# GpSimd's six row scatters of a tile, split into three and three over two rounds

## The diff under test

`scatter` becomes two stages. `scatter_first` keeps the three waits and starts the first three of the six DMAs; it now runs at lag 3, in the round in which DVE writes the tile's destinations. `scatter_rest` starts the other three at lag 4, one round later, without waits of its own. In a round POOL now runs: the power, the last three scatters of one tile, the first three of the next tile, and the end of the tile before both. The scatters' line is L1080 in the changed kernel; `scatter_end` and the stages behind it stand seven lines lower.

```diff
-            def scatter(k, u):
+            def scatter_slots(u, slots):
+                for j in slots:
+                    pool.indirect_dma_start(listd, bass.IndirectOffsetOnAxis(ap=dest[u][:, j:j + 1], axis=0),
+                                            row[u][:], None).then_inc(sem(f"scatter{u}"), 16)
+
+            def scatter_first(k, u):
                 t = 4 * k + u
-                if isinstance(t, int) and t == NT - 3:
-                    pair_rstd(NT, NT % 2)
                 pool.wait_ge(*ev("ln2_done", t))
                 pool.wait_ge(*ev("dest_done", t))
                 pool.wait_ge(*ev("tope_done", t))
                 settle(pool)
-                for j in range(K):
-                    pool.indirect_dma_start(listd, bass.IndirectOffsetOnAxis(ap=dest[u][:, j:j + 1], axis=0),
-                                            row[u][:], None).then_inc(sem(f"scatter{u}"), 16)
+                scatter_slots(u, range(K // 2))
+
+            def scatter_rest(k, u):
+                t = 4 * k + u
+                if isinstance(t, int) and t == NT - 3:
+                    pair_rstd(NT, NT % 2)
+                scatter_slots(u, range(K // 2, K))
...
-            tiles(pool, [(1, pair), (4, scatter), (5, scatter_end)], ways=4)
+            tiles(pool, [(1, pair), (4, scatter_rest), (3, scatter_first), (5, scatter_end)], ways=4)
```

## What the kernel has to compute

```python
x = layernorm(x + self_attention(x))                  # 16 heads, causal, ALiBi
x = layernorm(x + W * GroupNorm(cross_attention) @ wo_w)   # W = relu(x @ wg_w)

def ffn(x):                                           # 64 experts, 6 per token
    probs = softmax(x @ gate_w.T)
    topk_w, topk_idx = top_k(probs, 6)
    topk_w = topk_w / sum(topk_w)
    y = experts(x)                                    # silu(x @ w1.T) @ w2.T, inner width 176
    routed = einsum('teh,te->th', y, combine(topk_w, topk_idx))
    g, u = split(x @ shared_gate_up.T)                # inner width 352
    return routed + (silu(g) * u) @ shared_down.T

x = layernorm(x + ffn(x))
```

## Baseline

| | |
|---|---|
| median of 3 runs | 1321.03 us (1317.83, 1321.03, 1321.12) |
| profiled execution, own time | 1330.07 us |
| its span in the trace | 1328.2 us |
| busy share of the span | PE 75%, DVE 60%, POOL 42%, ACT 32% |
| POOL, row scatters L1087 | 192 instructions, 187.5 us |
| POOL, powers L1072 | 33 instructions, 23.6 us |
| mean granted PE clock of the span | 0.884 of full speed |

### One profiled run, no edit

One profiled execution on the slowest core, in us unless ns is written; L12 is line 12 of the kernel. 1 busy time (PEld: TensorE's weight loads), 2 busy tenths in 40 slices (PEclk: granted clock), 3 DMA queues, 4 the chain that ended last, 5 costly groups with the idle time before them and its releaser, 6 DMA issues.

```text
span 1328.2 us, 32577 instructions
## 1 busy us (share of the span) xinstructions
PE 993.3 (75%) x9046; PEld 836.9 (63%) x9046; DVE 792.7 (60%) x2513; ACT 419.9 (32%) x1061; POOL 556.5 (42%) x747
## 2 busy tenths in 40 slices
PE   6999999977787877777765888988889889883000
PEld 5788878766676766667653676777667667662000
DVE  6777777765545545555546445555555456553996
ACT  3555555533333333333320122222222222221121
POOL 0222222221555555555562344544554446444554
PEclk9999999998998898998885988899999899987555
DMA  8555555521222222222233545555665566544994
GB/s 256 161 179 180 180 180 180 176 81 33 75 82 76 75 79 78 74 82 74 75 126 97 165 132 176 181 161 181 187 203 164 173 190 197 167 132 161 297 307 162
DMA packets 136187, 197.10 MB, mean 148 GB/s; under 512 B 18397, under 2 KB 111062, under 8 KB 136152
## 3 DMA queue, kind: packets, MB, share of 16 engines
q1 hardware_dynamic: 70376, 106.16, 26.1%
q0 software_dynamic: 20032, 51.55, 10.7%
q10 hardware_dynamic: 45744, 38.96, 10.4%
HBM read 105.76 MB, written 95.03 MB: 151 GB/s over the span
## 4 chain that ended last, share of the span: by engine, by line
PE 56%; issue 11%; another core or an unknown queue 10%; DVE 10%; ACT 6%; ACTq 2%; DMA 2%; DVEq 1%; POOL 1%; SPq 0%; POOLq 0%
PE psum L778 8%; PE psum L801 7%; PE psum L556 5%; PE psum L735 4%; PE psum L782 4%; PE psum L795 4%; PE psum L811 3%; PE psum L746 3%; PE psum L615 3%; PE psum L569 2%; PE psum L545 2%; PE psum L580 2%; PE psum L594 1%; ACT arena L868 1%
## 5 line engine op out<-in xcount | busy, mean ns | idle before, releaser
L1105 POOL DMA_INDIRECT expert_results<-arena,udest x224 | 234.6, 1047 | 270.1 <-issue 241.5
L1087 POOL DMA_INDIRECT expert_rows<-row,dest x192 | 187.5, 977 | 58.5 <-issue 57.9
L1519 DVE COPY arena<-arena 128x896 f32 x224 | 129.9, 641 | 92.2 <-PE psum L782 71.3
L778 PE MATMUL psum<-arena 128*128 128x256 f32 x448 | 130.3, 441 | 63.5 <-ACT arena L1009 47.8
L778 PEld LDWEIGHTS psum<-arena 128*128 128x128 f32 x448 | 92.9, 218 | 84.3 <-ACT arena L1009 52.3
L1501 DVE COPY arena<-psum 128x512 f32<-128x512 f32 x112 | 72.1, 685 | 93.6 <-remote 52.1
L801 PE MATMUL psum<-arena 128*128 128x128 f32 x896 | 118.2, 286 | 0.0
L801 PEld LDWEIGHTS psum<-arena 128*128 128x128 f32 x896 | 107.4, 196 | 10.2 <-issue 10.1
L1061 POOL TENSOR_TENSOR xnb<-xn,c_bout 128x256 f32<-128x256 f32 x32 | 23.4, 731 | 209.9 <-DVE ln_r L1187 199.6
L1000 ACT ACTIVATE arena<-psum 128x512 f32<-128x512 f32 x56 | 33.5, 597 | 242.3 <-PE psum L782 170.2
L735 PE MATMUL psum<-x2t,c_sgu 128*128 128x128 f32 x768 | 105.5, 292 | 0.0
(11 more groups left out here) (206 smaller groups left out, 2024.9 us busy)
## 6 DMA issues: line engine op xcount, KB each, us to landing
expert_rows<-zeros SPq DMA_DIRECT2D x64, 536.0 KB, 4.9
arena<-expert_rows ACTq DMA_DIRECT2D x224, 134.0 KB
arena<-in_w_experts SPq DMA_DIRECT2D x64, 448.0 KB
arena<-expert_results SPq DMA_DIRECT2D x32, 768.0 KB, 5.3
xn<-in_x SPq DMA_DIRECT2D x32, 128.0 KB, 2.1
cbt<-in_ctx_t SPq DMA_DIRECT2D x32, 128.0 KB, 4.7
cn<-in_ctx SPq DMA_DIRECT2D x32, 128.0 KB, 2.1
xt<-in_x_t ACTq DMA_DIRECT2D x30, 128.0 KB, 4.9
```

Source lines behind the costliest of these rows:

```text
L778: pe.matmul(ps_uy[:, v, :], uhm[:, 4 * u + v, :], uw[:, 4 * u + v, 2 * (IM + IQ) + D:UW], start=True, stop=False)
L1087: pool.indirect_dma_start(listd, bass.IndirectOffsetOnAxis(ap=dest[u][:, j:j + 1], axis=0), row[u][:], None).then_inc(sem(f"scatter{u}"), 16)
L1105: pool.indirect_dma_start(yd, bass.IndirectOffsetOnAxis(ap=udest[u][:, v:v + 1], axis=0), uy[:, 4 * u + v, :], None, bounds_check=T * K - ...
L1519: dve.tensor_copy(uw[:, 4 * u + v, :], ring[:, bass.ds(e & (WS - 1), 1), :].rearrange("p a n -> p (a n)"))\
```

## On the chip

Run time went down by 3.2%.

The changed kernel takes 1281.3 us in the median of ten runs (1271.0 to 1301.3), the kernel before 1321.1 us (ten runs, 1308.5 to 1327.6); the ratio is 0.968 with a 95% interval of 0.964 to 0.972. The forecast was 1291 us in a range from 1264 to 1330. Single executions differ by some per cent: the ratios compare the faster executions of each kernel, while the traces of the kernel before (1330.07 us), the changed one (1291.56 us), e2 (1278.60 us) and e11 (1308.96 us) are of slower ones. The profiled execution has a span of 1289.7 us, 38.5 us less than before.

A forecast was written before the change was run, and what follows sets the result against it. The bound was taken as a loop of waits, the tanh held behind POOL's sixth scatter. -27 + 0.4 - 3.5 + 0 = -30 us took the profiled 1330.07 to 1300, the median to 1291 us, range 1264 to 1330.

The forecast's parts named there:

- What bounds a round: Second stretch: PE's signals are held during POOL's scatter row; the tanh starts 1.07 to 1.20 us behind the sixth scatter.
- The rule weighed beside it: Late rounds: engines block each other only through semaphores, so these rounds would gain and lose nothing.
- The gap in the late rounds: Before the fourth scatter in twelve late rounds, POOL stands still 1.06 to 1.30 us waiting for destinations.
- The price of 2.3 us a round: Late rounds: the gap frees the tanh, so the next power comes at +10.0 instead of +12.28, 2.3 us less.
- the term: All late rounds together: 12 x 2.3 = 27.6 us gained, taken as 27 for the shorter gaps.
- Early rounds stay as before: Early rounds: destinations come before the fourth scatter is due, so no gap opens and the row of six stays whole.
- the third rival: All rounds gain: early rounds get a gap too, 68 us less, 1253 us; chance 0.15.
- The edge between the rows with gaps of 1.04 and 1.28 us: Experts' scatters: 1.28 us held nothing, 1.04 us held; most late gaps taken as nearer 1.28, so the gain was chosen.
- the rival of the short gap: Late rounds: held signals miss the gap and come out behind a later sixth scatter; +8 us, 1329; chance 0.30.
- It is the later part of a row that holds: POOL's scatter rows: signals still come out in a row's first 3.5 us and are held only after that.
- The end: Behind the last power: nine scatters in a row instead of twelve, so DVE's L1425 starts earlier, 3.5 us gained.
- The front: Filling rounds: the first three scatters go one round earlier, but the tanh falls due early in their row; effect nothing.

The follow-up runs named there:

- e2: The changed kernel plus one unused 128x256 POOL add ahead of its new wait for destinations; ratio 0.960 to the kernel before, 1269.8 us.
- e11: Kernel before, six scatters in one round, with one unused 128x384 POOL add between third and fourth; ratio 0.950, 1286.8 us.
- e1: Kernel before, six scatters in one round, with one unused 128x256 POOL add between third and fourth; ratio 0.966, 1276.6 us.
- e3: The change with both scatter halves a round later, so POOL never waits between them; ratio 0.996 to the kernel before, 1322.2 us.
- e6: The change cut otherwise: four scatters of the older tile, the wait, two of the younger; ratio 1.004 to the kernel before, 1328.0 us.
- e12: e11 plus one unused 128x256 POOL add ahead of the first scatter, beside the power; ratio 0.942 to the kernel before, 1246.9 us.
- e7: The change cut otherwise: two scatters of the older tile, the wait, four of the younger; ratio 0.981 to the kernel before, 1299.9 us.
- e4: Kernel before with only the last three tiles' scatters split as in the change; ratio 1.005, 1323.1 us.
- e8: Kernel before with one unused POOL add ahead of all six scatters, not in their middle; ratio 1.006, 1332.9 us.
- e9: Kernel before, six scatters in one round, with two unused POOL adds between third and fourth; ratio 0.952, 1259.5 us.
- e13: e9 run again, the same kernel; ratio 0.946 to the kernel before, 1255.9 us.

## Review

### Why the prediction came out as it did

- **What bounds a round** (the tanh behind the sixth scatter): shown. e1, e3, e6 and e12 move or split the row and nothing on the other engines, and the tanh follows the row or its pause. The kept trace also records when each semaphore is counted up: in the round of the earlier trace rows the matmuls of the gate, the router L714 and the output projection L698 end at 456.84, 457.24 and 458.15, and their counts rise at 459.27, 459.33 and 459.39, one behind the other, while PE starts its next matmuls and the counts of ACT and DVE rise 0.01 us behind their instructions. The ends of matmuls are modelled in a trace, but delays of 1.2 to 2.4 us in this order are PE's signals held, not PE late. The rule weighed beside it, that engines do not block one another without a semaphore between them (the Trainium skill, "Trainium Architecture — The Big Picture", section "What this means for kernel authors"), would have had the added POOL work of e1 and e12 cost time or nothing; the runs disagree with it, by ratios of 0.966 and 0.942.
- **The gap in the late rounds** (1.06 to 1.30 us in twelve): these are the gaps of the twelve rounds' second and last members, not their range. By the same working the twelve have 0.89 to 1.31 us. In the changed kernel eight rounds have 0.97 to 1.26, and five more 2.6 to 2.9. The price of 2.3 us a round is met on the mean of these thirteen, 2.24, and so is the term, 29.1 us for 27, but partly by luck: the eight of the forecast's kind give 2.7 us each, the five others, which it did not foresee, 1.5. The eight beat the forecast since the gate matmuls end earlier behind the power than in the earlier trace rows, 6.06 for 6.98 us in the round at 461.13, where PE's clock is back at the upper level sooner. The two that stay longer at the lower level (mean clock of the round 0.70) take 10.24 and 10.46 us, the six others 9.1 to 9.5.
- **Early rounds stay as before:** right for eleven (12.38 us). It missed the five with gaps of 0.78 to 0.85 us, which give 9.2 us, about all that the sum is short of the trace (30 for 38.5). Only two of them stand behind a short round, as the third rival had it; two begin at a lower clock (0.64 and 0.50 in their first 4 us), and in one the gap stands where the program has no wait, which nothing here explains.
- **The edge between the rows with gaps of 1.04 and 1.28 us**: the prediction took the gain because most gaps were nearer to 1.28. That reading was wrong: of the twelve, 0.89 to 1.31 us, nine are nearer to 1.04 or below it. The choice came out right because in this stretch the edge lies lower, which no row of before had shown, so that was luck. Of gaps of 0.78 to 0.92 us some free the tanh and some don't; every one of 0.97 and more in the changed kernel did. In e12, held counts come out mostly 0.6 to 0.9 us behind the scatter ahead of a pause, which fits an edge there. So the rival of the short gap, which put the edge above these rounds' gaps, fell.
- **"It is the later part of a row that holds":** this step failed. It fits a row that starts after a pause. Behind a power that touches the row before, signals are held from the start [e7, e11, and the round of 10.66 us above]; the row has then begun in the round before. With the power's pause raised from 0.91 to 1.5 us this is gone [e12]. It is why the gaps of 2.6 us exist and why those rounds take 10.6 to 11.1 us.
- **The end** (3.5 us): the last destinations come 3.8 us sooner behind the last power, about what was forecast. But e4 shows that the cut of the end does not bring it alone, so its working, twelve scatters less three, was too simple.
- **The front** (nothing): the filling rounds are 0.8 us shorter; the 2.7 us before the first power also differ between kernels that share that code (303.3 to 306.6 us in the other runs here), so they are no effect of the change.

Left open: what in the chip holds PE's signals. The traces show when they are held and when they come out. None of the runs here tells apart the length of a row from the number of signals that PE has sent in it, and e8's 13 rounds, whose tanh comes before an unbroken row ends, belong to that question.

### What to carry to other kernels

Where ACT or DVE wait for "remote" though PE has finished, look at POOL: if a row of its indirect DMAs ends about 1 us before the wait does, break the row, even by useless work, and do not count a power between two rows as a break: 0.91 us with a power in it was none here. Place waits where they make such a pause, but not on something that is itself held: POOL's wait for the destinations gave a ratio of 0.968 here, two adds without any wait 0.946 to 0.952. After such a cut recheck the next round, since a shorter round brings two rows together.

### What was not expected of the hardware

A pause of 0.78 to 0.92 us between scatters frees PE's signals in some rounds and not in others. With one of 0.97 us and more, in which POOL waits, the tanh came before the row's end in all thirteen rounds of the changed kernel; with adds in the pause it did so in 28 of 29 rounds of e9 and of e13 (1.4 to 1.6 us) and in all of e12 (1.03), but only in 21 of 29 of e11 (1.03), since there the eight others had their signals held from the round's start. Two rows with 0.91 us between them hold like one. And where fewer rounds wait, PE is at the upper of its two clock levels for longer: its granted clock from 400 to 600 us is 0.90 in the kernel before, 0.93 with the change, and 1.00 in e12, with PE busy for 153, 162 and 168 of these 200 us.
